# A feature network on one core: order of the first tiles' products, of a pair's sums, and of the last additions and clips

## The edit

Three parts. The columns of the sums are laid out as S3, T1, S1, T3, S2, T2, S4, T4, so that S2 and T2 are made by one step over 640 columns, and a pair's sums have five steps instead of six. In the first four tiles, the products with the features' `low` follow each piece's other products, instead of standing behind those of all pieces. In the last group, both halves' additions come before both clips.

```diff
-T1, T3 = (slice(i * BATCH, (i + 1) * BATCH) for i in range(2))
-S3, S1 = (slice(2 * BATCH + i * P, 2 * BATCH + (i + 1) * P) for i in range(2))
...
+SUM_PART = 2 * (P + BATCH)
+def sum_columns(i):
+
+    at = i * (P + BATCH)
+    return slice(at, at + P), slice(at + P, at + P + BATCH)
+(S3, T1), (S1, T3), (S2, T2), (S4, T4) = (sum_columns(i) for i in range(4))
...
-SUM_STEPS = 6
+SUM_STEPS = 5
...
-                t13 = sums[:, b, 0:2 * BATCH].rearrange("p (i n) -> p i n", i=2)
+                first = sums[:, b, 0:SUM_PART].rearrange("p (i n) -> p i n", i=2)
+                t13 = first[:, :, P:]
...
-                s31 = sums[:, b, S3.start:S1.stop].rearrange("p (i n) -> p i n", i=2)
+                s31 = first[:, :, 0:P]
...
-                dve.wait_ge(sum_made, k * SUM_STEPS + 1)
-                step(T2, sums[:, b, T3], raw[:, u, WHITE], ALU.add)
-
                 dve.wait_ge(sum_made, k * SUM_STEPS + 2)
-                step(S2, sums[:, b, S1], raw[:, u, UPPER], ALU.add)
+                step(slice(S2.start, T2.stop), sums[:, b, S1.start:T3.stop], raw[:, u, SINGLES], ALU.add)
 
                 dve.wait_ge(sum_made, k * SUM_STEPS + 3)
                 step(T4, raw[:, v, WHITE], sums[:, b, T2], ALU.subtract)
 
-                dve.wait_ge(sum_made, k * SUM_STEPS + 4)
                 step(S4, raw[:, v, UPPER], sums[:, b, S2], ALU.add)
...
-            def finish(g, cols, bank, done):
+            def add(g, cols, bank, done):
 
                 dve.wait_ge(group_done, done)
                 dve.wait_ge(shared_made, GROUPS + 1)
                 nc.vector.tensor_tensor(clipped[:, g, cols], bank[:, cols], shared[:, g, cols],
                                         ALU.add).then_inc(added, 1)
+
+            def clip(g, cols, done):
                 dve.wait_ge(added, done)
...
             for g in range(GROUPS - 1):
-                finish(g, slice(0, BATCH), acc[g], g + 1)
+                add(g, slice(0, BATCH), acc[g], g + 1)
+                clip(g, slice(0, BATCH), g + 1)
             for i, (cols, bank) in enumerate(last_halves):
-                finish(GROUPS - 1, cols, bank, GROUPS + i)
+                add(GROUPS - 1, cols, bank, GROUPS + i)
+            for i, (cols, bank) in enumerate(last_halves):
+                clip(GROUPS - 1, cols, GROUPS + i)
...
                     for hb in range(HB):
                         product(s, side, hb, low, high, cols)
-                for i, at in enumerate(features):
-                    side, c = divmod(at.start - H, BATCH)
-                    cols = slice(c, c + at.stop - at.start)
 
                     pe.wait_ge(low_ready, before + i + 2)
```

More of the change, by code:

```diff
@@ L64 @@
 EXTRA = sum(len(p) for p in PIECES) - RING
-T1, T3 = (slice(i * BATCH, (i + 1) * BATCH) for i in range(2))
-S3, S1 = (slice(2 * BATCH + i * P, 2 * BATCH + (i + 1) * P) for i in range(2))
-SUM_PART = 2 * BATCH + 2 * P
-T2, T4 = (slice(SUM_PART + i * BATCH, SUM_PART + (i + 1) * BATCH) for i in range(2))
-S2, S4 = (slice(SUM_PART + 2 * BATCH + i * P, SUM_PART + 2 * BATCH + (i + 1) * P) for i in range(2))
+SUM_PART = 2 * (P + BATCH)
[3 more added lines that the diff above has]
+(S3, T1), (S1, T3), (S2, T2), (S4, T4) = (sum_columns(i) for i in range(4))
 SUMS = 2 * SUM_PART
 SUM_PARTS = (slice(0, SUM_PART), slice(SUM_PART, SUMS))
-SUM_STEPS = 6
+SUM_STEPS = 5
 PART_MADE = (2, SUM_STEPS)
```

## What the kernel has to compute

```python
wh = jnp.clip(white_features @ W_ft.T, 0.0, 1.0)     # W_ft: 256 x 5120
bh = jnp.clip(black_features @ W_ft.T, 0.0, 1.0)
x = jnp.concatenate([wh, bh], axis=1)
x = jax.nn.relu(x @ W1.T + b1)                       # W1: 32 x 512
x = jax.nn.relu(x @ W2.T + b2)
evaluation = x @ W3.T + b3
return evaluation * side_to_move[:, None]
```

## The kernel as it stood

| what | value |
|---|---|
| time, median of 3 runs | 116.34 us (116.04 to 116.6) |
| the profiled execution: its own time, and its span | 116.15 us, 114.4 us |
| granted TensorE clock | 0.999 |
| PE busy | 110.7 us, 97% of the span |
| DVE busy | 102.7 us, 90% |
| ACT busy | 70.9 us, 62% |
| step L322 of the sums, two groups of 16 steps each | 7.1 us each, mean 483 and 482 ns |
| chain that ended last | PE 91%, DMA 3%, DVE 2%, issue 1% |

### Its profile

How to read it: one execution, slowest core, us unless ns; L and a number is a source line. 1 busy time by engine, 2 the same in 40 slices (tenths; PEclk the granted TensorE clock), 3 DMA queues, 4 the chain that set the end, 5 groups by cost and what they waited for, 6 DMA issues and landing times.

```text
span 114.4 us, 1407 instructions
## 1 busy us (share of the span) xinstructions
PE 110.7 (97%) x515; PEld 89.1 (78%) x515; DVE 102.7 (90%) x128; ACT 70.9 (62%) x69; POOL 14.1 (12%) x29
## 2 busy tenths in 40 slices
PE   5999999999999999999999999999999999999982
PEld 2588888888888888888888888888888888788950
DVE  0579799999999999999999999999999999995861
ACT  4446776789689934999906999790770997000000
POOL 2000000000006000023000027993000000000000
PEclk9999999999999999999999999999999999999999
DMA  3999999999989999999999999999880000000000
GB/s 92 310 345 407 424 424 416 412 412 416 412 263 423 297 267 282 369 417 401 229 275 405 416 405 180 240 330 376 315 356 7 0 0 0 0 0 6 0 0 1
DMA packets 7438, 29.53 MB, mean 258 GB/s; under 512 B 1264, under 2 KB 1272, under 8 KB 7432
## 3 DMA queue, kind: packets, MB, share of 16 engines
q1 hardware_dynamic: 6056, 26.22, 58.5%
q0 software_dynamic: 1376, 3.23, 15.0%
HBM read 29.45 MB, written 0.00 MB: 257 GB/s over the span
## 4 chain that ended last, share of the span: by engine, by line
PE 91%; DMA 3%; DVE 2%; issue 1%; ACT 0%; SPq 0%; DVEq 0%
PE acc L438 53%; PE p L484 6%; PE p L483 6%; PE p L482 6%; PE acc L483 5%; PE acc L484 5%; PE acc L482 5%; PE acc L536 4%; DMA raw<-packed 3%; DVE clipped L407 1%; PE p L571 0%; ACT high L266 0%; DVE clipped L410 0%; PE p L553 0%; PE p L546 0%
## 5 line engine op out<-in xcount | busy, mean ns | idle before, releaser
L266 ACT ACTIVATE high<-raw 128x1280 fp32r<-128x1280 f32 (+3 forms) x45 | 44.8, 1031 | 8.3 <-DMA raw<-packed 8.2
L311 DVE TENSOR_TENSOR low<-raw,high 128x1280 fp32r<-128x1280 f32 (+3 forms) x33 | 30.6, 961 | 2.1 <-ACT high L266 1.6
L292 ACT ACTIVATE sums_high<-sums 128x1280 fp32r<-128x1280 f32 x16 | 20.2, 1272 | 16.1 <-DVE sums L336 14.4
L438 PE MATMUL acc<-high 128*128 128x512 f32 (+1 forms) x90 | 27.9, 392 | 0.1
L438 PE MATMUL acc<-high,low 128*128 128x512 f32 (+1 forms) x90 | 27.4, 385 | 0.0
L438 PE MATMUL acc<-low,high 128*128 128x512 f32 (+1 forms) x90 | 26.5, 384 | 0.0
L374 DVE TENSOR_TENSOR sums_low<-sums,sums_high 128x1280 fp32r<-128x1280 f32 x16 | 23.1, 1482 | 0.0
L438 PEld LDWEIGHTS acc<-high 128*128 128x128 f32 x90 | 16.8, 191 | 4.6 <-DVE high L356 0.6
L438 PEld LDWEIGHTS acc<-high,low 128*128 128x128 f32 x90 | 16.9, 190 | 3.4
L438 PEld LDWEIGHTS acc<-low,high 128*128 128x128 f32 x90 | 16.6, 188 | 3.4
L384 DVE TENSOR_TENSOR low<-raw,high 128x2560 fp32r<-128x2560 f32 x5 | 13.9, 2820 | 0.0
(11 more groups left out here) (78 smaller groups left out, 112.4 us busy)
## 6 DMA issues: line engine op xcount, KB each, us to landing
raw<-packed SPq DMA_DIRECT2D x38, 640.0 KB, 9.2
low<-packed POOLq DMA_DIRECT2D x6, 512.0 KB, 9.2
raw<-packed SPq DMA_DIRECT2D x2, 384.0 KB, 4.3
raw<-packed SPq DMA_DIRECT2D x2, 256.0 KB, 4.1
w_sb<-w1t POOLq DMA_DIRECT2D x1, 64.0 KB, 7.6
w_diag<-w2t POOLq DMA_DIRECT2D x4, 4.0 KB, 6.5
w_diag<-w3t POOLq DMA_DIRECT2D x4, 0.1 KB, 6.5
b_col<-b POOLq DMA_DIRECT2D x4, 0.1 KB, 6.5
```

Of the source, the lines that this page charges most:

```text
L266: nc.scalar.activation(high[:, s, cols], raw[:, s, cols], ACT.Copy).then_inc(high_ready, 1)
L292: nc.scalar.activation(sums_high[:, b, cols], sums[:, b, cols], ACT.Copy).then_inc(sums_high_ready, 1)
L311: nc.vector.tensor_tensor(low[:, s, cols], raw[:, s, cols], high[:, s, cols].bitcast(f32), ALU.subtract).then_inc(low_ready, 1)
L438: return nc.tensor.matmul(acc[side * HB + hb][:, cols], w[:, s, hb * P:(hb + 1) * P], x[:, s, start + cols.start:start + cols.stop], start ...
```

## Forecast, written ahead of the run

The prediction took TensorE as the bound between the start and the last layers. It summed 0.2 us in the first tile and 0.3 in the tail to 0.5 us off 116.34, predicting 115.85 us, range 115.35 to 116.4.

## Timing with the edit

The edit cost 0.72% of the run time.

| what | before | after |
|---|---|---|
| time, median of 7 runs | 116.34 us (115.89 to 117.14) | 117.40 us (116.86 to 117.67) |
| ratio to before, 95% interval | | 1.0072 (1.0041 to 1.0103) |
| the profiled execution: its own time, and its span | 116.15 us, 114.4 us | 117.49 us, 115.7 us |
| granted TensorE clock | 0.999 | 1.0 |
| chain that ended last | PE 91%, DMA 3%, DVE 2% | DVE 45%, DMA 20%, PE 12%, ACT 8% |

What follows compares the result with a forecast made beforehand.

Steps and rivals of the forecast that it cites:

- counted nothing for the sums: Pairs' sums on VectorE: making S2 and T2 in one 640-column step, eight times, was given no gain.
- TensorE is the bound: Between the start and the last layers: TensorE sets the time, its waits behind the opening being one entry of 0.3 us.
- The first tile's hole: TensorE, 5.18 to 5.33 us: moving the first piece's two remainder products into it was to gain 0.2 us.
- as TensorE then never waits: TensorE behind the first tile: with no later waits, the 0.2 us gained there was to reach the tail.
- The feared way to slower: First four tiles: a late remainder holds up the next piece's products, costing 0.8 us, for 116.8; slower had chance 0.07.
- The tail, both halves' additions ahead of both clips: Last group on VectorE: second clip to end 0.37 us earlier, at 109.89; 0.3 us taken as first-half products press on.

## Afterwards

### Why the prediction was wrong

The main cause is on VectorE. Merging two steps of a pair's sums left an order in which two steps each need the one right ahead of them. That made each of eight pairs 0.18 us longer on VectorE, 1.45 us in all (76.01 us instead of 74.56 from the first sums to the subtraction for the tiles behind the last pair). In the kernel before, TensorE already waited for that subtraction, so the loss came out on TensorE. With only the merged step taken apart again, the rest of the change left in place, the kernel took 115.81 us instead of 117.40.

- **The prediction counted nothing for the sums, since what VectorE saves "frees an engine that nobody waits for".** This step failed, twice over. First, it took the sign from the count of operations, and put at nothing what the new order would cost. The merge does make the work less: the two steps were busy 0.68 and 0.28 us, the one is busy 0.825. But a step that needs nothing of its predecessor starts about 0.08 us before that one's recorded end, and a step that needs it starts 0.03 us behind it. Before, T2 (sums of features) needed the step two back, and S2 (sums of weights) stood between T2 and T4, which needs T2; after, the merged step needs the one ahead, and T4 needs the merged step. Two starts of 0.11 to 0.13 us each were lost against about 0.07 won. The prediction had this price in its own rows: in the tail it let a clip start 0.52 us after the addition that it needs, which takes 0.42, and it did not ask the same of the sums. Swapping S2 and T2 in the kernel before, with nothing merged, cost 1.8 us (118.15) and so shows the order as the cause.

  The Trainium skill's page VectorE: DVE Perf Modes, in the section Rules for kernel authors, says of chained operations "Don't try to fuse for perf — DRAIN happens regardless. Minimize op *count*, not sems". In all, this merge gave no gain either; but the count did not decide, as one operation less was slower here, and the measurement goes before the rule. The Trainium skill's page Perfetto Trace Analysis, in the section DVE / Act Engine Instruction, has the next instruction begin its prefetch once the one ahead has finished executing, while the recorded end waits for the write's acknowledgement and the semaphore comes after it; the 0.08 us ahead of the end and the 0.03 us behind it agree with this order of events.
- **That nobody waits for VectorE, and that TensorE is the bound, was read from TensorE's list of waits.** The list left out a small wait. Before, VectorE began the subtractions for the tiles behind the last pair at 94.84 us, ended the first at about 97.66, and TensorE's next product started 0.06 us behind that, at 97.72. Its hole there, 0.14 us (0.37 less a product's 0.23), was too small for the list. VectorE's first idle time from there on was at 103 us. With no slack at that place, whatever VectorE loses is lost, and whatever TensorE alone gains ahead of it is waited away.
- **The first tile's hole was predicted to give 0.2 us, and, "as TensorE then never waits", to reach the tail.** Both parts failed. The hole was one execution's: the next piece's rounding began at 4.86 us there, and at 4.46 and 4.50 in two profiles with the same order of the first tiles, which show a hole of 0.07 us and none. With the first tiles' order alone the kernel took 116.24 us, a ratio of 0.9992 with an interval that holds 1. In its profile the first tile was 0.04 us shorter, and TensorE, 0.13 us ahead at the end of the pairs, waited 0.18 us for VectorE there.
- **The feared way to slower, a late remainder that holds up the next piece (116.8 us), did not happen.** TensorE's list of waits after the change has no entry for a remainder of the first tiles.
- **The tail, both halves' additions ahead of both clips, was predicted to give 0.37 us at the second clip and 0.3 at the end.** This held: the second clip ends 0.40 us sooner behind the last product, and with this part of the change alone the kernel took 115.89 us, a ratio of 0.9972 (0.9949 to 0.9995), which makes 0.33 us.

The sum as the runs have it: 1.45 us lost on VectorE less 0.40 us in the tail makes 1.05 us; the medians differ by 1.06, the ratio makes 0.84 with an interval of 0.48 to 1.20 us. That the sum meets the medians so closely is in part luck: the two profiled executions differ by 1.34 us, as the first sums also began 0.25 us later in the one after the change.

### What to carry to other kernels

On an engine that works without a pause, list for each step how far back its sources were made: an independent step between a producer and its consumer can be worth more than a merged operation. Compare starts, since lost overlap hardly shows as idle time. A short list of waits says who waits long, not how near the next engine is; look for the place where two chains meet and for the hole there, and measure the stretch of the second chain from its first to its last step. A hole that one profile shows in the opening may be that execution's own; see whether other runs have it before it is given a price.

### What the runs showed of the hardware

A dependence between neighbouring steps of VectorE cost 0.11 to 0.13 us here: behind a step of 256 columns the next one started 0.45 us after that step's start instead of 0.34. The profile puts only 0.3 us for eight such steps down as idle, as the groups of VectorE's steps after the change show (busy us, mean ns, then idle us ahead of them).

```profile
L327 DVE TENSOR_TENSOR sums<-sums,raw 128x640 f32<-128x640 f32 x8 | 6.6, 825 | 0.3
```

The landing of the second tile varied between runs: its rounding started at 6.64 us in the kernel before, at 7.22 after the change, at 7.22 with the merged step taken apart, at 6.47 with S2 ahead of T2, at 6.53 with the first tiles' order alone and at 7.57 with the last additions and clips alone. The stretch of the pairs on VectorE, by contrast, was the same within 0.01 us in the four kernels that had the old order of the sums (74.56, 74.57, 74.57 and 74.56 us).
